# Fill split around the first expert block's weights, normalisation in halves, and two reordered lists of loads and copies

**Profile.** How to read it: one execution, slowest core, us unless ns; L and a number is a source line. 1 busy time by engine, 2 the same in 40 slices (tenths; PEclk the granted TensorE clock), 3 DMA queues, 4 the chain that set the end, 5 groups by cost and what they waited for, 6 DMA issues and landing times.

```text
span 1059.8 us, 15986 instructions
## 1 busy us (share of the span) xinstructions
PE 807.5 (76%) x4929; PEld 592.1 (56%) x4933; DVE 609.9 (58%) x1806; ACT 415.7 (39%) x722; POOL 192.8 (18%) x289
## 2 busy tenths in 40 slices
PE   2678888871799579569999649829988637984797
PEld 2335676651599434356777435629888523443575
DVE  5984689994487467532333544665544265745565
ACT  1434568860466165123343200105544205530232
POOL 2000000001443100010000102756777610001000
PEclk9989999995899689958999859959999857995799
DMA  5869990899993000000000011138998310000001
GB/s 206 317 239 306 361 357 30 280 327 344 379 346 114 16 1 0 20 2 11 21 19 11 4 57 38 41 117 245 299 267 232 89 56 0 1 0 11 5 16 50
DMA packets 88704, 138.69 MB, mean 131 GB/s; under 512 B 11985, under 2 KB 35647, under 8 KB 86592
## 3 DMA queue, kind: packets, MB, share of 16 engines
q1 hardware_dynamic: 84032, 133.44, 39.1%
q0 software_dynamic: 4096, 4.25, 1.2%
q10 hardware_dynamic: 512, 0.20, 0.1%
HBM read 64.87 MB, written 77.15 MB: 134 GB/s over the span
## 4 chain that ended last, share of the span: by engine, by line
PE 57%; DVE 18%; DMA 6%; issue 5%; SPq 5%; POOL 4%; ACT 3%; POOLq 0%; ACTq 0%; DVEq 0%
PE ps L769 11%; PE ps L943 8%; PE ps L952 8%; PE ps L658 4%; PE ps L717 4%; PE ps L785 3%; PE ps L672 3%; SPq L356 3%; DVE arena L1419 2%; PE ps L888 2%; PE ps L896 2%; DMA arena<-in_f_wr 2%; PE ps L620 2%; DMA y_by_token<-arena,x_normed 2%; ACT x_normed L1050 2%
## 5 line engine op out<-in xcount | busy, mean ns | idle before, releaser
L1773 DVE SCALAR_TENSOR_TENSOR x_residual<-ps,arena,x_residual 128x128 f32<-128x128 f32 x256 | 72.1, 344 | 103.6 <-PE ps L952 103.4
L769 PE MATMUL ps<-arena 128*128 128x512 f32 x256 | 114.8, 612 | 12.1 <-DVE arena L1547 12.1
L672 PE MATMUL ps<-arena 128*128 128x198 bf16 (+1 forms) x1024 | 103.8, 252 | 23.8 <-DVE arena L1421 8.8
L1050 ACT ACTIVATE x_normed<-arena 128x1024 bf16<-128x1024 f32 x96 | 104.9, 1141 | 30.8 <-DVE arena L1419 30.5
L952 PEld LDWEIGHTS ps<-arena 128*128 128x128 f32 x768 | 96.4, 193 | 30.3 <-issue 29.6
L672 PEld LDWEIGHTS ps<-arena 128*128 128x128 bf16 x1024 | 86.9, 99 | 42.2 <-issue 22.2
L1152 ACT ACTIVATE arena<-ps,arena 128x512 f32<-128x512 f32 x96 | 66.0, 688 | 111.2 <-PE ps L943 110.6
L572 POOL DMA_INDIRECT y_by_token<-arena,x_normed x96 | 94.5, 984 | 37.9 <-issue 20.4
L509 POOL TENSOR_TENSOR ln_rstd<-ln_var_eps,minus_half 128x16 f32<-128x16 f32 x7 | 21.5, 3066 | 419.0 <-DVE ln_var_eps L1240 419.0
L943 PE MATMUL ps<-x_normed_t,arena 128*128 128x512 f32 x192 | 96.2, 613 | 1.6 <-DVE x_residual L1758 1.6
L952 PE MATMUL ps<-arena 128*128 128x128 f32 x768 | 96.7, 276 | 0.0
(11 more groups left out here) (294 smaller groups left out, 1264.8 us busy)
## 6 DMA issues: line engine op xcount, KB each, us to landing
x_by_expert<-blank_rows SPq DMA_DIRECT2D x32, 2064.0 KB, 23.1
arena<-in_f_w SPq DMA_DIRECT2D x96, 257.0 KB
arena<-in_adjt SPq DMA_DIRECT2D x8, 1024.0 KB, 7.5
arena<-x_by_expert SPq DMA_DIRECT2D x96, 64.5 KB
mask_t<-in_adjt SPq DMA_DIRECT2D x6, 1024.0 KB, 7.8
arena<-in_f_wr SPq DMA_DIRECT2D x1, 4112.0 KB, 21.5
arena<-in_f_wr SPq DMA_DIRECT2D x2, 1028.0 KB, 20.5
x_normed<-in_adjt SPq DMA_DIRECT2D x2, 1024.0 KB, 6.5
```

The source lines that it names most:

```text
L672: last = mm(PS[:, 4 * half + i // 2, (i % 2) * 198:(i % 2 + 1) * 198], M1[:, j % M1R, i * P:(i + 1) * P], VH[:, j, h, :, :] if isinstance( ...
L769: last = mm(PS[:, c, :], XV[:, j, :], QT[:, j % 2, c * CH:(c + 1) * CH], start=(j == 0), stop=(j == T - 1))
L1050: A(REACH[:, f % 4, :], ABC[:, h, ib * HB:(ib + 1) * HB], ACT.Relu, bias=NB[:, j, h:h + 1], scale=-BIG).then_inc(S("g0.reach"), 1)
L1773: last = V.scalar_tensor_tensor(X[:, tt, :], PS[:, 4 + s % 2, t * P:(t + 1) * P], M["cmb"][:, tt, bass.ds(2 * q + b, 1)], X[:, tt, :], ALU ...
```

**Starting point.**

- time, median of 3 runs: 1065.78 us (1065.06 to 1068.76)
- profiled execution: its time, its span: 1061.58 us, 1059.8 us
- busy PE, DVE, ACT, POOL: 76%, 58%, 39%, 18% of the span
- bytes moved by DMA: 138.69 MB, mean 131 GB/s
- g0 ends (L1448): 242.28 us
- DMA from 230 to 284 us: 355 GB/s
- mean granted PE clock, 154 to 230 us, 230 to 286 us, 286 to 350 us: 1.00, 0.73, 1.00
- ACT copy of a value part (L1022, L1026), of a score chunk (L1010): 1.07 us, 0.69 us
- DVE bn_aggr x16 (L1238), scalings x16 (L1245), in g1: 1.15 us, 4.19 us

**Reference program.**

```python
def _layernorm(x, axis=-1, eps=1e-05):
    m = jnp.mean(x, axis=axis, keepdims=True)
    v = jnp.var(x, axis=axis, keepdims=True)
    return (x - m) / jnp.sqrt(v + eps)
...
x_prime = jnp.einsum('nd,hdf->hnf', input, weights) + biases[:, None, :]
s_src = jnp.einsum('hnf,hf->hn', x_prime, phi_src)
s_dst = jnp.einsum('hnf,hf->hn', x_prime, phi_dst)
S = jax.nn.leaky_relu(s_src[:, :, None] + s_dst[:, None, :], negative_slope=0.2)
mask = adj.astype(jnp.float32) + jnp.eye(N, dtype=jnp.float32) > 0
attention = jax.nn.softmax(jnp.where(mask[None], S, -1e9), axis=-1)
h = jnp.einsum('hij,hjf->hif', attention, x_prime)          # 4 heads
...
h = jax.nn.relu(flat @ Wi.T + bi)                            # f0
for l in range(2):
    shared = (jnp.einsum('nd,shd->snh', h, Ws[l]) + bs[l][:, None, :]).mean(axis=0)
    routed = jnp.zeros_like(h)
    for e in range(16):
        routed = routed + jnp.where((route == e)[:, None], h @ Wr[l, e].T + br[l, e], 0.0)
    h = jax.nn.relu(shared + routed + h)
out = h @ Wo.T + bo
```

**Change tried.** Five edits. The queue issues 17 fills (before: 14) ahead of the expert weights, one fill (before: 4, 3, 3) behind each of the three groups, and 12 (before: 8) behind the last weights of f0. Every normalisation but that of f2 is made in two halves of eight tiles, each with its own power on POOL. The second and later adjacency tiles are issued only once x has landed. The broadcast copy of the bias in g0, which waits for the small weights, stands behind the statistics. In g0 ACT copies the score chunks earlier among the value parts, and DVE makes the first low parts later.

```diff
--- before.py
+++ after.py
@@ -60,7 +60,7 @@
 def stage_counts():
 
     counts = {}
-    for stage, n in dict(stats=T, veps=1, rstd=1, xn=T, xnt_ps=T, xnt=NC).items():
+    for stage, n in dict(stats=T, veps=2, rstd=2, xn=T, xnt_ps=T, xnt=NC).items():
         counts[stage] = {p: n for p in PHASES}
     for stage, n in dict(max=1, gmax=1).items():
         counts[stage] = {p: n for p in ("g0", "g1", "g2", "g3")}
@@ -363,6 +363,8 @@
                 load(gw[g]["a"], dram[f"g{g}_a"], f"w_g{g}")
             for j in range(T):
                 before = [k for k in range(j) if ADJ_OF[k] == ADJ_OF[j]]
+                if j == 1:
+                    sp.wait_ge(*at("x_in", 16))
                 if before:
                     sp.wait_ge(*at("mask", before[-1] + 1))
                 elif ADJ_OF[j] == 3:
@@ -389,12 +391,12 @@
             def experts0(first, last):
                 load(WR[:, 0, first:last, :], dram["f0_wr"][0, first:last].rearrange("e p w -> p e w"), "w_f0r0")
 
-            blank(14)
+            blank(17)
             load(x_sent[E2 * CAP:XROWS, :], BLANK[:, 0:XW], "f2.blanked")
             for h, (first, last) in enumerate(((0, 3), (3, 7), (7, 11))):
                 sp.wait_ge(*at("g0.m1", (HEADS + h + 1) * T))
                 experts0(first, last)
-                blank((18, 21, 24)[h])
+                blank(18 + h)
             sp.wait_ge(*at("x_done", 1))
             load(WI, dram["f0_wi"], "w_f0")
             load(BI, dram["f0_bi"], "w_f0")
@@ -503,10 +505,12 @@
 
             def rstd(ph):
 
-                pool.wait_ge(*at(f"{ph}.veps", 1))
                 if ph == "g0":
                     pool.wait_ge(*at("ident", 1))
-                nc.gpsimd.tensor_tensor(RSTD[:], VEPS[:], MHALF[:], ALU.pow).then_inc(S(f"{ph}.rstd"), 1)
+                for k in range(2):
+                    own = slice(k * TH, (k + 1) * TH)
+                    pool.wait_ge(*at(f"{ph}.veps", k + 1))
+                    nc.gpsimd.tensor_tensor(RSTD[:, own], VEPS[:, own], MHALF[:, own], ALU.pow).then_inc(S(f"{ph}.rstd"), 1)
 
             def all_max(ph, n):
                 pool.wait_ge(*at(f"{ph}.max", 1))
@@ -1026,18 +1030,16 @@
                 nc.scalar.copy(VH[:, v * VG:(v + 1) * VG, :, 1, :], VF[:, v * VG:(v + 1) * VG]).then_inc(S("g0.mid"), 1)
 
             high(0)
-            abc(4, 6)
+            abc(4, 8)
             high(1)
+            abc(8, 12)
             middle(0)
-            abc(6, 8)
+            abc(12, 16)
             high(2)
             middle(1)
-            abc(8, 11)
             high(3)
             middle(2)
-            abc(11, 14)
             middle(3)
-            abc(14, 16)
             far = [0]
 
             def reach(upto):
@@ -1231,17 +1233,23 @@
 
             def norm(ph):
 
-                for t in range(TH if ph == "f0" else 0, T):
-                    V.bn_stats(STATS[:, t, :], X[:, t, :]).then_inc(S(f"{ph}.stats"), 1)
+                for k in range(2):
+                    own = slice(k * TH, (k + 1) * TH)
+                    for t in range(k * TH, (k + 1) * TH):
+                        if ph != "f0" or k:
+                            V.bn_stats(STATS[:, t, :], X[:, t, :]).then_inc(S(f"{ph}.stats"), 1)
+                    for t in range(k * TH, (k + 1) * TH):
+                        dve.wait_ge(*at(f"{ph}.stats", t + 1))
+                        last = V.bn_aggr(MV[:, t, :], STATS[:, t, :])
+                    link(last)
+                    V.tensor_scalar(VEPS[:, own], MV[:, own, 1], EPS, None, ALU.add).then_inc(S(f"{ph}.veps"), 1)
+                if ph == "g0":
+                    dve.wait_ge(*at("w_g0", 16 * 5))
+                    V.tensor_copy(bias0tb, bias0t[:].rearrange("p (h a) -> p h a", a=1).to_broadcast([FH, HEADS, P])).then_inc(S("g0.bias_t"), 1)
+                    masks(2)
                 for t in range(T):
-                    dve.wait_ge(*at(f"{ph}.stats", t + 1))
-                    last = V.bn_aggr(MV[:, t, :], STATS[:, t, :])
-                link(last)
-                V.tensor_scalar(VEPS[:], MV[:, :, 1], EPS, None, ALU.add).then_inc(S(f"{ph}.veps"), 1)
-                if ph == "g0":
-                    masks(2)
-                dve.wait_ge(*at(f"{ph}.rstd", 1))
-                for t in range(T):
+                    if t % TH == 0:
+                        dve.wait_ge(*at(f"{ph}.rstd", t // TH + 1))
                     V.tensor_scalar(XN[:, t, :], X[:, t, :], MV[:, t, 0:1], RSTD[:, t:t + 1], ALU.subtract, ALU.mult).then_inc(S(f"{ph}.xn"), 1)
 
             def routes():
@@ -1278,8 +1286,6 @@
             V.tensor_scalar(RG[0:GROUPS], RGI[0:GROUPS], float(-N), None, ALU.add)
             link(V.tensor_copy(RCOL[0:GROUPS], RCOLI[0:GROUPS]))
             V.tensor_scalar(ROH[0:GROUPS], RCOL[0:GROUPS, 0:E0], RID[0:GROUPS, 0:1], None, ALU.is_equal).then_inc(S("f0.onehot"), 1)
-            dve.wait_ge(*at("w_g0", 16 * 5))
-            V.tensor_copy(bias0tb, bias0t[:].rearrange("p (h a) -> p h a", a=1).to_broadcast([FH, HEADS, P])).then_inc(S("g0.bias_t"), 1)
             dve.wait_ge(*at("x_in", 16))
             norm("g0")
             dve.wait_ge(*at("g0.wa", 1))
@@ -1341,12 +1347,12 @@
             masks(7)
             weigh(2)
             rest(1)
-            low(0)
             weigh(3)
             masks(8)
+            low(0)
             rest(2)
+            masks(10)
             low(1)
-            masks(10)
             rest(3)
             low(2)
             masks(12)
```

**After the run.** Run time went down by 4.3%.

| | before | after |
|---|---|---|
| time, median of 4 runs | 1066.88 us (1065.06 to 1068.76) | 1020.38 us (1018.62 to 1023.43) |
| ratio to before | | 0.9567, 95% interval 0.9536 to 0.9598 |
| profiled execution, its span | 1061.58 us, 1059.8 us | 1023.43 us, 1021.7 us |

(Before has one more run here than in the table ahead of the prediction.) The two profiled executions lie at the quick end of before and at the slow end of after: their spans differ by 38.1 us, the medians by 46.5. The last part shows what makes up such differences. A difference of a microsecond or two between kernels therefore decides nothing.

A forecast was written before the change was run, and what follows sets the result against it. The prediction took the kernel as bound by one chain, shortened in three stretches: 19 us at the start of f0, 13 in normalisations, 7 at the front of g0. Sum 39 us, so 1027 us, within 1014 to 1042.

The forecast's parts named there:

- the prediction's 39: Whole kernel: total saving in us, 19 at the start of f0, 13 in normalisations, 7 at the front of g0.
- Start of f0: From the end of g0 to f0's steady loop: queue empty, x and weights both at about 262, 19 us saved.
- Normalisation: g1, f1, g2, g3 and f3: halved power takes about 1.7 us, first scaling about 2.6 us earlier, 13 us in all.
- Front of g0: Statistics and score chunks no longer wait, perhaps 4 and 6 us, limited to 7 us in all.
- The cut: Front of g0: the later adjacency and the first low part limit the gains of 4 and 6 to 7 us.
- The 6: Front of g0: us gained when the last score chunks, ending at 63.6, no longer hold back the mask sums.
- The reading of the edits: Front of g0: bias copy waiting for small weights delays the statistics; the adjacency, now later, limits the gain.
- the 4 us: Front of g0: gained when statistics, beginning at 13.50, no longer stand behind the bias copy waiting for small weights.

**Why the time fell by 46 us, and where the prediction's 39 was short.**

**The main cause** is a set of waits, each taken off the one path that all phases share. By putting each part back alone: the placing of the fills 22.7 us, the halved normalisation 16.7, the order of ACT's copies in g0 11.1, the place of the bias copy about 5 (5.4 together with the wait for x, which alone made 0.5). These add to 55.5, more than 46.5, because the parts help each other: with the fills placed as before, 4.9 us of the front's earlier end of g0 are lost to the queue, and PE waits for the queue at the start of f0, so that the 2.9 us of the halved normalisation there would be hidden too. The traces of before and after have 15.0 us less in g0 and 16.1 in f0; with an estimate of 14.5 us for five more normalisations, at the 2.9 us by which the first scaling comes earlier, that makes 45.6, beside 46.5 measured. The two traces themselves have only 6.9 us in those five phases, because of the clock in g1 and f1 (see the last part).

**Start of f0: right about the queue, wrong about what comes last behind it; 19 us forecast, 16.1 found.** The prediction said that fills in front of f0's weights set its start, that the queue would be empty at the end of g0, and that x and the weights would then arrive together, some 20 us after it. The queue was empty: the first weight was issued 0.2 us after the end of g0 instead of 6.2. They did not arrive together. x was quicker than forecast, with the first expert product 17.9 us after g0 ended; the second layer's weights were slower, 22.1 us, and set the start. They had been priced at 355 GB/s for 6.2 MB. From the end of g0 until they had landed the queue moved 323 GB/s on average, because it starts empty (230 GB/s in the first five microseconds of the table below), and 7.1 MB in all; the weights are 6.3 MB of it, so the fills issued behind them took some 0.8. Columns of the windows: stretch, length, busy us (instructions) of PE, weight load, DVE, ACT, POOL, then granted clock, DMA share, GB/s.

```profile
229.50:234.50 5.00, 3.66 (x15) 2.60 (x15) 4.96 (x27) 1.50 (x3) 2.50 (x3) 0.50 0.93 230
234.50:239.50 5.00, 5.00 (x12) 2.39 (x12) 1.07 (x6) 2.97 (x6) 0.00 (x0) 0.79 1.03 398
...
250.30:255.30 5.00, 5.00 (x30) 5.00 (x31) 4.45 (x10) 0.62 (x2) 0.84 (x4) 0.66 1.10 313
```

The last line is the other loss: in the first 5 us of the steady loop the granted clock was 0.66 on average, which is part of the time at the lower level, where before it was 1.00 from 281.7 to 290.0 us. The first product of the second layer took 2.04 us, not 1.13: up to its start 17.4 us were saved, over the whole of f0 16.1. What the prediction did not see is that the placing of the fills is worth more than this when the front is also faster: with the old placing put back alone the kernel took 22.7 us longer.

**Normalisation: right, 13 us forecast for five phases, 14.5 by estimate,** and about 3 more in f0 that the prediction had folded into its 19. It had 1.7 us for a power over 8 columns, from 2.96 for 16 and 1.04 for 4; it took 1.64 to 1.84 outside g0. The gain per phase was 2.9 us, not 2.6. With the normalisation whole again the kernel took 1037.0 us, 16.7 more, of which its trace puts 2.9 in f0 and 0.3 in g0; that leaves 13.5 for the five. In g0 this part gave only 0.4 us, since the first two masks fill DVE while POOL works: the first scaling came at 17.16 us with halves and at 17.58 without.

**Front of g0: the mis-sized term, 7 us forecast, 15.0 measured.** The prediction had 4 us for the statistics that no longer wait, 6 for the score chunks, and then cut the sum to 7, because the later adjacency and the first low part would limit it. The cut was wrong: the adjacency did not limit (mask sums of 23.07 us without a break, DVE waiting 1.33 us for one adjacency tile, where it waited 1.23 before), and taking away the wait for x, so that the adjacency came earlier again, moved the time by 0.5 us. The 6 was small as well: ACT's order alone, put back, cost 11.1 us. In the old order the last two chunks stood behind the last value part, which itself waits for DVE. With everything else new that part ran from 57.1 us and the two chunks ended at 59.3, and PE began its mask sums at 59.4 us in place of 50.0.

**The reading of the edits** had one flaw: it put the 4 us down to the small weights, rightly (with the bias copy and the wait for x both as before the kernel took 1025.8 us), but gave the wait for x a cost, an adjacency that comes late. No cost and no gain of it can be told: the change without it took 1020.9 us, with it 1020.4.

**The sum.** The time lies inside the range of 1014 to 1042 us, but partly because the misses have different signs: f0 gave 2.9 us less than forecast, the front of g0 8.0 more, the normalisations some 1.5 more.

**What to carry to other kernels.**

A queue that works off its list in order has its own schedule: filler placed in front of loads that become possible late should be counted in bytes against the gap until they are wanted, and what does not fit goes behind them; until then a gain upstream can be partly lost to the queue, as 4.9 of 13.0 us were here. A helper engine's long operation over many columns (2.96 us here) can be cut in two so that it lies inside the other engine's next half, and the gain comes in each of the phases. Ask which copy in an in-order list is the last that the next stage waits for, and whether it stands behind work that itself waits: moving it cost nothing and gave 11 us.

**What the runs showed of the hardware.**

**The granted clock of PE rises at different points of the same code.** The kernel before and the changed kernel with the whole normalisation put back have the same code in f1, yet it took 150.4 us in the profile of the first and 153.2 in that of the second. (In the six kernels that normalise in halves it took 150.0 to 150.1.) Windows of the same stretch of f1 (24 to 32 us after its first statistics), first before, then the kernel with the whole normalisation:

```profile
469.70:477.70 8.00, 6.32 (x40) 4.94 (x41) 2.25 (x5) 3.51 (x5) 0.00 (x0) 0.71 0.01 2
```

```profile
444.90:452.90 8.00, 6.29 (x28) 4.65 (x29) 1.49 (x5) 3.58 (x5) 0.00 (x0) 0.50 0.00 0
```

At 0.71 PE ran part of the stretch at 2.4 GHz and got through 40 products; at 0.50, that is 1.2 GHz throughout, 28. In g1 it is alike: 96.2 to 99.2 us over the kernels with halves, and the same 32 small products took 4.76 us before (granted clock 0.82 in the five microseconds in which they began) and 6.99 after (0.50). So the 38.1 us between the two profiles are not the measure of the change. The 2.5 us that g1 seems to lose are in line with such a draw: g1 took 96.8 us in the run without the wait for x, and with the whole normalisation put back 99.8, not the 96.7 of before. In f1 it is less clear, as all six kernels with halves agree there and only two profiles have the whole normalisation. If the clock took back 2.6 us of every f1 with halves, the whole normalisation put back would not have cost 3.1 there; but what decides where the clock rises is open.

**A power on POOL takes longer while DVE makes masks.** Over 16 columns it took 2.91 to 2.96 us in six phases, with DVE idle, and 3.84 in g0 of before; over 8 columns 1.67 beside the statistics and 3.04 when DVE's first mask began beside it:

```profile
11.54 1.67 POOL L513 TENSOR_TENSOR ln_rstd<-ln_var_eps,minus_half 128x8 f32<-128x8 f32 x1 [8.05 <-DVE ln_var_eps L1245]
...
13.76 3.04 POOL L513 TENSOR_TENSOR ln_rstd<-ln_var_eps,minus_half 128x8 f32<-128x8 f32 x1 [0.55 <-DVE ln_var_eps L1245]
13.92 1.21 DVE L1226 TENSOR_SCALAR mask_t<-mask_t 128x2048 bf16<-128x2048 int32 x1
...
15.53 1.22 DVE L1226 TENSOR_SCALAR mask_t<-mask_t 128x2048 bf16<-128x2048 int32 x1
```

The Trainium skill, SBUF — State Buffer, section "SBUF: two separate sides", says that a DVE operation in a two-port mode and a GpSimd operation take turns at a shared pair of ports. The first mask is in line with that, the second is not. What this power lost, 1.37 us, is the time from its start to the end of the first mask at 15.13 us; with the front loads as before, where power and mask overlapped for 1.06 us (17.23 to 18.29), it took 2.73 us, 1.06 more than 1.67. But the second mask, from 15.53 to 16.75 us, lay wholly inside the power, and neither took longer for it. No run here takes the masks away, so the cause is not shown. It costs nothing in the change: the scalings waited for the masks, not for POOL.
